# A GNN kernel's permutation matrices compared on GpSimd, with their row loads issued three slots ahead

### What does this kernel compute?

```python
h = jnp.maximum(_layernorm(x, axis=-1), 0.0)              # x: 12500 x 16
# first layer, 400,000 edges, K = 16 products of two hat functions per edge
x_j = x[col]                                               # here x is h, col is dst
t = (bx[:, :, None] * by[:, None, :]).reshape(-1, 16)      # from edge_attr_2
for k in range(16):
    msg = msg + t[:, k, None] * (x_j @ w_flat[k])
out = segment_sum(msg, row, num_segments=N_NODES)          # row is src, x = x + out
# second layer: an edge network on edge_attr_16, gathered by src, summed by dst, a mean
x = x + layer1(relu(layernorm(x)), edge_attr_16, src, dst)
```

### Which lines change?

The constants give SyncE four of a slot's five row transfers, GpSimd one. VectorE no longer compares `order` with the partition's number: the same instruction is put behind GpSimd's row transfer of the slot. GpSimd issues the order transfer of the slot three further on, so three are issued before the loop, and three more at its end that nothing uses (two waits on ScalarE cover them). TensorE, which before waited for `perm` alone, now waits for `perm` and `tnk`. `SLOTS` is 5, `order` and `perm` keep their five buffers.

```diff
@@ -57,7 +57,8 @@
 PAIRS = [(0, 2), (2, 4), (4, 5)]
 THIRD = [0, 1, 2, 0, 1]
 PREP_SLOT = 18
-BY_SP = 3
+BY_SP = 4
+AHEAD = 3
 NEAR_ROWS = 16 * (GT - BY_SP) * TURNS
 SORT_STEPS = P // 8
 OFTEN = 1e-9
@@ -526,17 +527,27 @@
                 pool.wait_ge(rows_stored[slot], 16 * (FREE + (BLOCKS + 1 - slot // (LO // GB)) // 2))
             dst_first = dst_in.rearrange("(b t e) -> b t e", t=BTILES, e=P)[:, :, 0:2]
 
+            order_of = order_rows.rearrange("b (s t) r -> b s (t r)", t=GT)
+            pool.sem_inc(perm_ready, SLOTS)
+
+            def load_order(b, sl):
+
+                pool.wait_ge(order_stored, b * 16 + 16)
+                pool.wait_ge(perm_ready, b * BSLOTS + (sl + 1))
+                pool.sem_inc(ids_settled, 1)
+                nc.gpsimd.dma_start(order[:, sl % SLOTS, :, :].rearrange("p t r -> p (t r)"),
+                                    order_of[ds(b, 1), sl, :].to_broadcast([P, COLS])).then_inc(order_here[sl % SLOTS], 16)
+
             def load_turns(b):
 
                 nc.gpsimd.dma_start(tile_base2[:, :, :], dst_first[ds(b, 1), :, :]).then_inc(base2_here, 16)
                 pool.wait_ge(base2_here, b * 16 + 16)
-                pool.wait_ge(order_stored, b * 16 + 16)
                 for sl in range(BSLOTS):
                     t, s = sl // SLOTS, sl % SLOTS
-                    pool.wait_ge(perm_ready, b * BSLOTS + (sl + 1))
-                    pool.sem_inc(ids_settled, 1)
-                    nc.gpsimd.dma_start(order[:, s, :, :].rearrange("p t r -> p (t r)"),
-                                        order_rows[ds(b, 1), sl * GT:(sl + 1) * GT, :].rearrange("a t r -> a (t r)").to_broadcast([P, COLS])).then_inc(order_here[s], 16)
+                    if sl + AHEAD < BSLOTS:
+                        load_order(b, sl + AHEAD)
+                    else:
+                        load_order(b + 1, sl + AHEAD - BSLOTS)
                     pool.wait_ge(pair_done, b * (3 * BSLOTS) + (3 * sl + 6))
                     pool.sem_inc(ids_settled, 1)
                     for j in range(BY_SP, GT):
@@ -544,7 +555,13 @@
                         node = pool.value_load(tile_base2[0:1, tile, 0:1], min_val=0, max_val=N_NODES - 1)
                         nc.gpsimd.dma_start(p_near[:, s * GT + j, :],
                                             p_rows[ds(node, LO), :].rearrange("n (k c) -> (n k) c", c=PARTS * F)).then_inc(h_here[s], 16)
-
+                    pool.wait_ge(order_here[s], b * (16 * BT) + (t * 16 + 16))
+                    pool.sem_inc(ids_settled, 1)
+                    nc.gpsimd.tensor_scalar(perm[:, s, :, :].rearrange("p t r -> p (t r)"), order[:, s, :, :].rearrange("p t r -> p (t r)"),
+                                            iota_row[:, 0:1], None, ALU.is_equal).then_inc(perm_ready, 1)
+
+            for sl in range(AHEAD):
+                load_order(0, sl)
             with pool.Fori(0, NBLOCKS) as b:
                 load_turns(b)
             pool.wait_ge(h_stored, 16)
@@ -694,6 +711,8 @@
                 nc.scalar.copy(ids[:, 0, :], ends[1][:, 0:TURN]).then_inc(ids_ready, 1)
                 root_of_variance(1)
                 act.wait_ge(sums_added, BLOCKS)
+                for sl in range(AHEAD):
+                    act.wait_ge(order_here[sl], 16 * (TURNS + 1))
                 nc.scalar.copy(sums.rearrange("p (a b) -> p a b", b=WIN),
                                zero[0:F + 1, 0:WIN].unsqueeze(1).to_broadcast([F + 1, SPAN // WIN, WIN])).then_inc(sums_zero, 1)
                 nc.scalar.copy(ps_iota, iota_p[:, 0:WIN]).then_inc(ps_iota_ready, 1)
@@ -849,7 +870,6 @@
                 link(nc.vector.tensor_scalar(hs[:, :, :], hs[:, :, :], 0.0, None, ALU.max))
 
             dve.sem_inc(t_ready, 2)
-            dve.sem_inc(perm_ready, SLOTS)
             dve.sem_inc(lhs_ready, KG)
             for h in (0, 1):
                 dve.sem_inc(msg_taken[h], FREE)
@@ -1010,9 +1030,6 @@
                         wide8[:, THIRD[s], :, :].rearrange("p t (n k) -> p t n k", k=K),
                         t_parts[:, THIRD[t], q, s * GT:(s + 1) * GT, :].unsqueeze(2).to_broadcast([P, GT, LO, K]), ALU.mult)
                 last.then_inc(t_ready, 1)
-                dve.wait_ge(order_here[s], b * (16 * BT) + (16 * t + 16))
-                nc.vector.tensor_scalar(perm[:, s, :, :].rearrange("p t r -> p (t r)"), order[:, s, :, :].rearrange("p t r -> p (t r)"),
-                                        iota_row[:, 0:1], None, ALU.is_equal).then_inc(perm_ready, 1)
 
             def scatter_operands(kb, g):
 
@@ -1417,6 +1434,7 @@
                 entry, bank = pair_entry(b, sl, x)
                 if x == 0:
                     pe.wait_ge(perm_ready, b * BSLOTS + (sl + 1 + SLOTS))
+                    pe.wait_ge(t_ready, b * BSLOTS + (sl + 3))
                 pe.wait_ge(ring_free, entry + 1)
                 for j in range(*PAIRS[x]):
                     for q in range(PARTS):
```

### What did one profiled run look like?

How to read it: one execution, slowest core, us unless ns; L and a number is a source line. 1 busy time by engine, 2 the same in 40 slices (tenths; PEclk the granted TensorE clock), 3 DMA queues, 4 the chain that set the end, 5 groups by cost and what they waited for, 6 DMA issues and landing times.

```text
span 6569.4 us, 167418 instructions
## 1 busy us (share of the span) xinstructions
PE 5612.0 (85%) x44202; PEld 4217.2 (64%) x44202; DVE 5054.8 (77%) x12503; ACT 2278.3 (35%) x4708; POOL 3596.1 (55%) x4668
## 2 busy tenths in 40 slices
PE   3388788788888788878879999999999999999998
PEld 2266566666666566656656777777777777777776
DVE  5599899899899999989966666666666666666666
ACT  3466666666666666666620000000000000000000
POOL 0334344334333333433327777777777777777775
PEclk8599899899999989989989999999999999999999
DMA  7522222222222222222201111111111111111111
GB/s 111 49 47 46 48 47 46 48 47 46 49 46 46 48 47 46 47 46 47 43 17 26 29 29 27 29 26 29 26 29 28 27 29 26 29 26 29 27 29 26
DMA packets 598964, 253.60 MB, mean 39 GB/s; under 512 B 483903, under 2 KB 558566, under 8 KB 598022
## 3 DMA queue, kind: packets, MB, share of 16 engines
q0 software_dynamic: 150800, 133.43, 12.0%
q1 hardware_dynamic: 447222, 109.79, 9.3%
HBM read 226.33 MB, written 16.44 MB: 37 GB/s over the span
## 4 chain that ended last, share of the span: by engine, by line
PE 27%; DVE 24%; issue 19%; POOL 18%; ACT 4%; SPq 3%; DMA 2%; DVEq 2%; POOLq 0%; ACTq 0%; PEldq 0%
POOL g L559 18%; PE acc L1467 9%; PE acc L1619 9%; DVE space L1036 8%; DVE space L1028 4%; DVE g L1281 3%; DVE space L1008 2%; DMA g<-h_rows,ids 2%; PE ps_s L1424 2%; PE ps_s L1581 2%; DVE g L1014 1%; PE ps_o L1581 1%; ACT g L629 1%; PE ps_s L1453 1%; DVE late L1054 1%
## 5 line engine op out<-in xcount | busy, mean ns | idle before, releaser
L559 POOL DMA_INDIRECT g<-h_rows,ids x2500 | 2365.6, 946 | 891.4 <-issue 715.7
L1467 PE MATMUL acc<-space 125*128 125x391 f16 (+46 forms) x15350 | 2072.2, 280 | 241.2 <-DVE space L1036 234.0
L1619 PE MATMUL acc<-g,late 128*128 128x273 f32 x6250 | 1679.8, 418 | 228.3 <-DVE g L1281 224.2
L1467 PEld LDWEIGHTS acc<-space 125*128 125x128 f16 x15350 | 1230.0, 99 | 692.4 <-DVE space L1036 313.7
L545 POOL DMA_DIRECT2D late<-p_rows x1250 | 741.1, 593 | 1614.1 <-issue 1242.7
L1619 PEld LDWEIGHTS acc<-g,late 128*128 128x128 f32 x6250 | 1199.3, 199 | 566.7 <-DVE g L1281 273.5
L1281 DVE TENSOR_TENSOR g<-late,acc 128x1280 f32<-128x1280 f32 x625 | 926.9, 1483 | 721.0 <-ACT acc L717 721.0
L649 ACT CAST space<-ps_s 128x512 f16<-128x512 f32 x1875 | 953.7, 514 | 985.1 <-PE ps_s L1424 924.1
L1036 DVE TENSOR_SCALAR space<-iota_hi,late 125x772 f16<-125x772 f16 (+59 forms) x3200 | 991.1, 377 | 9.0 <-PE acc L1467 7.6
L1424 PE MATMUL ps_s<-g,space 128*128 128x128 f16 x6250 | 703.7, 231 | 295.1 <-DVE g L1014 241.5
L717 ACT COPY acc<-g 128x80 f32<-128x80 f32 x500 | 115.9, 232 | 1805.3 <-DMA g<-h_rows,ids 1805.3
(11 more groups left out here) (168 smaller groups left out, 4405.8 us busy)
## 6 DMA issues: line engine op xcount, KB each, us to landing
space<-order_rows POOLq DMA_DIRECT2D x625, 160.0 KB, 3.4
late<-src_rows SPq DMA_DIRECT2D x126, 320.0 KB
g<-h_rows,ids POOLq DMA_INDIRECT x2500, 2.3
late<-p_rows SPq DMA_DIRECT2D x1875, 8.0 KB, 1.9
late<-in_edge_attr SPq DMA_DIRECT2D x625, 40.0 KB, 1.7
late<-p_rows POOLq DMA_DIRECT2D x1250, 8.0 KB, 2.0
p_rows<-g SPq DMA_DIRECT2D x26, 512.0 KB, 2.6
late<-in_edge_attr SPq DMA_DIRECT2D x26, 125.0 KB
```

The source lines that it names most:

```text
L559: nc.gpsimd.indirect_dma_start(out=g[:, s, j, KF:KF + F], out_offset=None, in_=h_rows, in_offset=bass.IndirectOffsetOnAxis(ap=ids[:, par, ...
L1467: last = nc.tensor.matmul(acc[:, bank, at:at + n], lhs[0:BTILES, g % KRING, q, r - KSTART[g], :], oh_hi[0:BTILES, r % OH_RING, off:off + n ...
L1619: last = nc.tensor.matmul(z_acc[:, par, :], oh_win[:, half, j, :], g[:, s, j, :], start=(s == 0 and j == 0), stop=(s == SLOTS - 1 and j == ...
```

### How long did it take before?

| | |
|---|---|
| median of 3 runs | 6570.51 us (6567.98 to 6572.23) |
| the profiled execution, its time and its span | 6571.09 us, 6569.4 us |
| TensorE matmul busy | 5612.0 us (85%) |
| VectorE busy | 5054.8 us (77%) |
| ScalarE busy | 2278.3 us (35%) |
| GpSimd busy | 3596.1 us (55%) |

### What happened to the run time?

Run time went up by 4.8%.

| | before | after |
|---|---|---|
| median | 6569.24 us (6566.19 to 6572.23) | 6887.82 us (6886.57 to 6889.33) |
| the profiled execution, its time and its span | 6571.09 us, 6569.4 us | 6888.11 us, 6886.4 us |
| VectorE busy | 5054.8 us | 5325.7 us |
| GpSimd busy | 3596.1 us | 4438.7 us |

The kernel became slower: the ratio is 1.0485, with a 95% interval of 1.0467 to 1.0503. That is 318 us, or 0.51 us for each of the 625 slots of five tiles in the first layer.

The account below looks back on a forecast made before the run. The prediction took VectorE's chain of work per slot as the limit, with TensorE close behind. From 6570 us it took off 90 for the freed VectorE and added 30 for slowed instructions: 6510 us, range 6400 to 6670.

Parts of the forecast that it names:

- VectorE sets the pace late in a block, TensorE stands close behind: First layer, late in a block: VectorE, busy 9.93 of 10 us, was taken as the limit, TensorE at 9.44 and 9.87.
- Half of the freed 188 us reaches the end, 90 us: First layer: 625 slots each free 0.30 us of VectorE, 188 us in all; half, 90 us, was counted as gain.
- GpSimd needs about 0.7 us for the comparison, by its iota of 512 columns in 0.552 us: GpSimd's comparison of 640 columns, estimated from its iota; with two transfers about 3.5 us of a 5 us slot.
- I charge 30 us for slowed VectorE instructions: First layer: the forecast's allowance, 30 us in all, for VectorE being slowed while GpSimd computes.
- The sentence on the other side: Rival: VectorE stands still up to 0.7 us per GpSimd comparison, losing 0.2 us a slot, about 6695 us; slower given 0.4.
- Latency is no matter: Order row arrives three slots early, destination's slot is free about four slots before TensorE needs it; no cost was counted.
- SyncE's fourth row transfer should fit as well: SyncE, per slot of the first layer: it was expected to have room for a fourth row transfer; no cost was counted.

### Why was the prediction wrong?

The measured outcome, 318 us slower, has one main cause: GpSimd's comparison and certain instructions of VectorE hold each other up. Where they meet, VectorE's one-hots, products and casts stand still for a part of the 2.1 us that the comparison takes. With all else kept and GpSimd's comparison cut from 640 columns to 8, the changed kernel goes from 6888 to 6600 us; with SyncE also back at three row transfers, the same cut is worth 441 us (6884 to 6443 us). VectorE's busy time goes with it: 4874 us without the stops, 5357 with them, although it runs the same instructions. A comparison whose result nobody reads, added on GpSimd while VectorE keeps its own, costs 211 us (6697 to 6908 us, the latter one execution), so it is not that anybody waits for the matrix. How it adds up: 133 us gained by taking the comparison off VectorE, 441 us lost by computing on GpSimd, 4 us for the split, which gives +312 us. These are steps from one kernel to the next and so must add up to the difference between the ends; the 6 us to the measured 318 are the difference between chips (the kernel before took 6575.7 us on one, 6569.2 on the other).

Point by point:

- *VectorE sets the pace late in a block, TensorE stands close behind.* Right. Beside the kernel with the comparison on VectorE, the early order transfer and three row transfers on SyncE (6575 us), VectorE's busy time moved by -181 us and the time by -132 with 8 columns on GpSimd, by +301 and +309 with all 640, and by +337 and +334 with the unused comparison. The changed kernel moved by +270 and +313; there VectorE is also idle for 40 us more.
- *Half of the freed 188 us reaches the end, 90 us.* The direction is right, the size too small: with the comparison off VectorE, 8 columns left on GpSimd and three row transfers on SyncE, the kernel took 6442.5 us against 6575.7, a gain of 133 us.
- *GpSimd needs about 0.7 us for the comparison, by its iota of 512 columns in 0.552 us.* This is the first step that failed. It takes at least 1.89 us and 2.11 us on the mean. The rate is 2.5 ns a column, by 1889 ns for 640 and 1089 ns for 320 columns. That is three times the rate of the iota, which reads no operand: 228 ns for 128 columns and 552 ns for 512 are 0.84 ns a column. On this the GPSIMD Engine Reference of the Trainium skill (section "Engine selection") calls operations with one input "roughly line-rate"; at the 1.2 GHz that its overview page, Trainium Architecture — The Big Picture, gives for this engine, 640 columns would be an estimated 0.53 us, and the measured 1.89 us decides.
- *I charge 30 us for slowed VectorE instructions.* This is the step that turned the sign. The charge was 441 us at the 3:2 split. In the changed kernel VectorE saves 0.30 us a slot by the move and loses 0.73 us a slot in stops (5325.7 against 4869.9 us of busy time, over 625 slots). The sentence on the other side had both engines excluding each other, with a loss of 0.2 us a slot and so 6695 us. Its direction was right, but it took the comparison at 0.7 us, and the measured 6888 us lies well above.
- *Latency is no matter.* For the permutation matrix it holds as far as the traces show: the added comparison that nobody waits for costs as much time (334 us) as it costs VectorE busy time (337 us), and TensorE's waits ahead of the multiplication by the matrix are 242 us for VectorE's comparison before, and 154 us for GpSimd's plus 105 us for VectorE's coefficients after, with 58 us more for which the trace names nobody. No run varied this alone. For the rows it did not hold: with four transfers on SyncE and the comparison on VectorE, TensorE waits 92 us for them between 1000 and 3000 us, where the kernel before waits for none.
- *SyncE's fourth row transfer should fit as well.* Wrong where it could show. A row transfer costs SyncE 1.13 us, four 4.5 us of a slot of 5, and with 8 columns on GpSimd SyncE waits for nobody between 1000 and 3000 us. With the comparison on VectorE the fourth transfer costs 122 us (6575 to 6697), with 8 columns on GpSimd 158 us (6443 to 6600). In the changed kernel it costs 4 us, inside the spread, because VectorE is slower than SyncE there: SyncE waits 165 us of 2000 for VectorE's sort. Without the stops the change would still have ended at about 6600 us, no faster than before, as the kernel with 8 columns and four transfers shows.

The exclusion can be read from the trace alone. VectorE's one-hots (a tensor_scalar on 16-bit data), its 16-bit products of two SBUF operands and a cast reach 2409, 1562 and 1995 ns at their longest, while the reduction from PSUM and the search for the eight largest never pass 657 and 296 ns. One-hots that meet no comparison never pass 428 ns. The page SBUF — State Buffer of the Trainium skill (section "Who interferes with whom") names the same classes: an instruction in a two-port mode, or one with two SBUF inputs against a GpSimd instruction that reads SBUF, shares an exclusively held port pair with GpSimd, and whichever starts second blocks. On the classes and on both sides waiting the trace agrees: GpSimd's own comparison lasted up to 4093 ns. On the length it does not. The page has the pair held for the whole instruction; here, beside comparisons of 1.9 us that were not held up themselves, 157 of 158 stretched products were done 0.67 us or more before the comparison ended, and 266 products that started later inside a comparison took their usual time. The profile's spans on GpSimd are rough, but the measurement decides. Stops of 0.52 us for a product and 0.23 us for a one-hot (medians), and comparisons that fall beside other instructions, are why a slot loses 0.73 us and not 1.9. The lock itself was not looked at in any run here; what the runs show is that the stops come and go with the width of GpSimd's instruction.

Open: the same comparison added 482 us to VectorE's busy time at a 3:2 split and 456 us at 4:1, but 338 us where VectorE kept its own comparison too. The number of one-hots that met it goes the same way, 1239, 855 and 541, so where in VectorE's sequence GpSimd's instruction falls seems to decide; no run varied that by itself.

### What carries over to other kernels?

Moving an elementwise instruction from a full VectorE to an idle GpSimd pays only if VectorE saves more by it than it loses in stops: here a 16-bit comparison that took 0.30 us of VectorE's time took 1.9 us on GpSimd and cost VectorE 0.73 us in stops. Price such an instruction by one of its own kind, never by one that reads nothing, and look at the largest durations of the neighbour's instructions beside their mean. And count the queue engines as engines: a fourth transfer of 1.13 us made SyncE the slowest of all at a slot of 5 us (with 8 columns on GpSimd), which no busy share shows, only its empty list of waits and its 21% of the chain.

### What did the runs show of the hardware?

- GpSimd's tensor_scalar on 16-bit data runs at 2.5 ns a column (least durations 303 ns for 8, 1089 for 320, 1889 for 640). All 640 columns took 0.38 us on VectorE, a fifth of that.
- The same instruction stretched VectorE's 16-bit one-hots, its products of two SBUF operands and its casts when they met it, but never a reduction from PSUM (657 ns at most) or a search for the eight largest (296 ns at most). Beside a comparison of 1.9 us that was not held up itself, the stretched products were done within 1.22 us of its start (157 of 158), and products that started later ran at their usual length; of 79 stretched one-hots 71 were done only 0.14 to 0.23 us after its end.
- Even 8 columns on GpSimd have a median of 682 ns over a least of 303, on a core whose VectorE hardly pauses; that GpSimd waits its turn there is likely, but was not tested.
- SyncE issues a transfer whose address it loads from memory every 1.13 us on the mean (44 in 49.75 us), though the issue itself is 0.33 us. Loading the address takes 0.27 us and register operations and a check 0.24 us; the rest lies in gaps between them.
